# Grouped attention in an interleaved order, and one overflow block computed before the experts

**Profiler page.** The page is one execution under the profiler, slowest core; times in us unless marked ns, Lnnn a source line. Parts: engine busy times, 40 slices in busy tenths (PEclk is TensorE's granted clock), DMA queues, the critical chain, the costliest instruction groups (busy, mean ns, idle before and its releaser), DMA issues. The chain is left out here.

```text
span 1003.5 us, 17466 instructions
## 1 busy us (share of the span) xinstructions
PE 899.9 (90%) x5857; PEld 642.7 (64%) x5864; DVE 669.8 (67%) x1572; ACT 420.8 (42%) x1134; POOL 375.3 (37%) x279
## 2 busy tenths in 40 slices
PE   2899989999889995868899979999999949999997
PEld 2687744444478873744378647777777727778786
DVE  5899968889689988876377698787767531222221
ACT  2566641000146555752455336565655512122222
POOL 1776403333476732506545503333333430111111
PEclk9999999999899997987999999999999969999999
DMA  6100079999400007202356392311110149534200
GB/s 210 59 1 0 1 199 306 319 313 311 170 1 1 0 1 190 87 0 92 112 169 203 91 332 73 112 54 51 51 51 26 43 157 318 190 110 141 93 12 20
DMA packets 87259, 117.17 MB, mean 117 GB/s; under 512 B 12464, under 2 KB 75949, under 8 KB 86781
## 3 DMA queue, kind: packets, MB, share of 16 engines
q1 hardware_dynamic: 77455, 88.15, 29.1%
q10 hardware_dynamic: 4408, 15.46, 4.4%
q0 software_dynamic: 5328, 12.70, 3.5%
HBM read 68.08 MB, written 50.16 MB: 118 GB/s over the span
## 5 line engine op out<-in xcount | busy, mean ns | idle before, releaser
L1016 PE MATMUL psum<-m_W,lnT 128*128 128x512 f32 x256 | 114.2, 598 | 0.7 <-DVE acc L928 0.7
L410 POOL TENSOR_TENSOR prob<-prob,a_rden 128x1232 f32<-128x1232 f32 x30 | 67.5, 2249 | 58.4 <-DVE a_rden L506 58.4
L1016 PEld LDWEIGHTS psum<-m_W,lnT 128*128 128x128 f32 x256 | 47.2, 190 | 59.0 <-issue 56.5
L2907 ACT ACTIVATE prob<-psum,x_b 128x320 f32<-128x320 f32 x64 | 33.7, 527 | 117.1 <-PE psum L2963 117.1
L2574 PE MATMUL psum<-g_VW,pT 128*128 128x256 f32 (+1 forms) x320 | 72.5, 382 | 1.6 <-ACT pT L2461 1.5
L1001 POOL TENSOR_TENSOR m_masked<-m_rel,m_mrow 128x1232 f32<-128x1232 f32 x16 | 41.8, 2614 | 82.9 <-DMA masked_bias<-m_masked 62.0
L2769 POOL DMA_INDIRECT out_x<-x_yt,x_X x20 | 19.8, 991 | 135.3 <-DVE x_yt L2846 135.3
L2574 PEld LDWEIGHTS psum<-g_VW,pT 128*128 128x128 f32 (+1 forms) x320 | 59.5, 190 | 11.2 <-issue 3.7
L2232 POOL TENSOR_TENSOR g_qr<-g_t 128x1024 f32<-128x1024 f32 x15 | 35.4, 2359 | 71.1 <-DVE g_t L2305 71.1
L2239 POOL TENSOR_TENSOR prob<-prob,g_rden 128x1232 f32<-128x1232 f32 x15 | 33.7, 2247 | 67.6 <-DVE g_rden L2340 67.6
L2524 PE MATMUL psum<-g_Wq,lnT 128*128 128x512 f32 x128 | 58.0, 596 | 0.7 <-ACT lnT L2435 0.7
(11 more groups left out here) (464 smaller groups left out, 2235.6 us busy)
## 6 DMA issues: line engine op xcount, KB each, us to landing
routed_rows<-hole SPq DMA_DIRECT2D x8, 2210.0 KB, 33.5
masked_bias<-m_masked ACTq DMA_DIRECT2D x16, 616.0 KB, 7.5
g_bias<-masked_bias SPq DMA_DIRECT2D x16, 616.0 KB, 3.8
m_xb<-routed_rows SPq DMA_DIRECT2D x39, 130.0 KB
m_rel<-in_rel_bias ACTq DMA_DIRECT2D x8, 616.0 KB, 9.6
expert_rows<-hole SPq DMA_DIRECT2D x1, 4680.0 KB, 32.4
g_early_w<-in_L_ffn_w SPq DMA_DIRECT2D x8, 512.0 KB, 4.6
g_early_w<-in_L_ffn_w SPq DMA_DIRECT2D x4, 1024.0 KB, 5.9
```

The source lines that it names most:

```text
L410: nc.gpsimd.tensor_tensor(heads(c.prob[b]), heads(c.prob[b]), rden[b][:, :].unsqueeze(2).to_broadcast([P, H, SK]), ALU.mult).then_inc(norm ...
L1016: last = nt.matmul(c.ps[p][:, :], c.lnT[b][:, k * P:(k + 1) * P], W[:, k, p * 512:(p + 1) * 512], start=(k == 0), stop=(k == KC - 1))
```

**Timings so far.**

| | before |
|---|---|
| median of 3 runs | 1004.54 us (1004.16 to 1007.02) |
| profiled execution: time / span | 1005.3 / 1003.5 us |
| PE busy over the span | 899.9 us (90%) |
| attention of this layer, about | 572 to 803 us of the span |
| routing and scatters of the last four tiles | 803.4 to 825.0 us |
| eight experts | 825.0 to 968.3 us |
| overflow blocks, to the end | 968.3 to 1003.5 us |

**Task.**

```python
# grouped attention: 16 heads of 64 over 77 context rows, 4 key/value heads, rotary positions
Q = _apply_rope((q @ Wq) split in heads, cos_q, sin_q)
scores = jnp.einsum('bhqd,bhkd->bhqk', Q, K) * scale + rel_pos_bias[:, rel][None]
x = x + (softmax(where(mask, scores, -1e9)) @ V) @ Wo
# experts: E = 8, C = 320 places each, D = 256, H = 1024; x is normalised first
eid = jnp.argmax(softmax(xf @ router_w + router_b), axis=-1)
rank = (cumsum(onehot)[arange(N), eid] - 1)
valid = rank < C
y = relu(buf @ w1 + b1) @ w2 + b2             # of the expert, for rows with a place
yov = relu(xf @ ow1 + ob1) @ ow2 + ob2        # of one shared network, for all others
x = x + where(valid, y[eid, pos], yov)
```

**Modification.** In the attention, the PE's step is split: the queries are multiplied in two halves, the probabilities transposed and multiplied in three parts, and these pieces alternate. The rotation runs a step earlier (tile t+2 in step t), the normalised rows are transposed for t+3, the transposes share two PSUM banks, other groups of tiles are normalised together, and fewer dummy matmuls (`keep_warm`) are issued.

In `moe3`, block 0 of the overflow is reserved for rows of the first twelve tiles; the overflow of the last four is placed from block 1 on where block 0 is not full (`free`, `start`). The block is loaded and computed after the first twelve tiles' scatters, ahead of the first expert; the overflow weights are loaded at the start of the stage. Nine dummy matmuls before the first expert are dropped.

```diff
@@ slots
-    chain(nv.tensor_tensor(slotf, slotf, over, ALU.subtract))
+    chain(nv.scalar_tensor_tensor(out=slotf, in0=slotf, scalar=free, in1=over, op0=ALU.subtract, op1=ALU.subtract))
...
@@ attn_gqa, vector
         def step(t, q):
             b = q % 2
-            if inside(t + 1):
-                rope(t + 1, 1 - b)
             if inside(t):
                 shift(t, q)
...
             route(t)
+            if inside(t + 2):
+                rope(t + 2, b)
...
             if inside(t):
                 sums(t, b)
...
@@ attn_gqa, tensor, step
+            early = t in (-1, 0)
+            if inside(t + 1) and not early:
+                q_transpose(t + 1, 1 - b)
+            if inside(t + 2):
+                queries(t + 2, b, 0)
...
-                prob_transpose(t - 1, 1 - b)
+                prob_transpose(t - 1, 1 - b, 0)
+            if inside(t + 2):
...
+                queries(t + 2, b, 1)
+            if inside(t + 1) and early:
+                q_transpose(t + 1, 1 - b)
+            if inside(t - 1):
+                prob_transpose(t - 1, 1 - b, 1)
...
-                output(t - 1, 1 - b)
-            if inside(t + 2):
-                lnT(t + 2, b)
-            if inside(t + 1):
-                q_transpose(t + 1, 1 - b)
+                output(t - 1, 1 - b, 0)
+                prob_transpose(t - 1, 1 - b, 2)
             route(t)
-            if inside(t + 2):
-                queries(t + 2, b)
+            if inside(t - 1):
+                output(t - 1, 1 - b, 1)
+            if inside(t + 3):
+                lnT(t + 3, 1 - b)
+            if inside(t - 1):
+                output(t - 1, 1 - b, 2)
             back(t)
-            if t == NT - 2:
-                keep_warm(c, c.ps[0], 10)
+        step(-3, 1)
         step(-2, 2)
-        keep_warm(c, c.ps[0], 12)
+        keep_warm(c, c.ps[0], 6)
@@ moe3, sync
-            sp.wait_ge(c.scat, 16 * NT)
+            sp.wait_ge(c.scat, 16 * LAST)
+            sp.dma_start(Xe[:, :], xd[OV0:OV0 + P, :]).then_inc(s["first_in"], 16)
+            sp.wait_ge(s["scat"], 16 * (NT - LAST))
             load_x(0)
@@ moe3, vector
+            nv.tensor_scalar(start[:, :], free[:, 0:1], 0.0, float(OV0), ALU.max, ALU.add)
...
-            chain(nv.tensor_scalar(nbf[:, 0:1], nbf[:, 0:1], float(OV0), None, ALU.add))
+            chain(nv.tensor_tensor(nbf[:, 0:1], nbf[:, 0:1], start[0:1, :], ALU.add))
...
-            nv.tensor_scalar(nbi[:, :], nbf[:, 1:2], 2.0, None, ALU.max).then_inc(s["nb_ok"], 1)
+            nv.tensor_scalar(nbi[:, :], nbf[:, 1:2], 3.0, None, ALU.max).then_inc(s["nb_ok"], 1)
...
+            over_normal(0)
+            over_copy(0)
             normal_rows(0)
             x_copy(0)
+            over_finish(0)
@@ moe3, tensor
-            pe.wait_ge(c.scat, 16 * NT)
-            keep_warm(c, c.ps[3], 9)
+            over_transpose(0)
+            pe.wait_ge(s["ow_in"], 16 * (KC + 1))
+            over_step(0)
             x_transpose(0)
             for e in range(E3):
...
+            over_step(1)
             pe.wait_ge(s["nb_ok"], 1)
-            with pe.Fori(1, nb) as n:
+            nb = pe.value_load(nbi[0:1, 0:1], min_val=3, max_val=OVB)
+            with pe.Fori(2, nb) as n:
                 over_step(n)
```

More of the change, by code:

```diff
@@ L1144, in first_expert, with slots @@
     return nv.tensor_tensor(tiles(hot), tiles(tmp), wide(first), ALU.is_equal)
-def slots(c, dve, r, u, ranks, chain, read, nth=1):
+def slots(c, dve, r, u, ranks, chain, read, nth=1, free=0.0, start=float(E3 * CAP)):
     nv = c.nc.vector
@@ L1159, in slots @@
     chain(nv.scalar_tensor_tensor(out=slotf, in0=c.first[:, ones8], scalar=-float(CAP), in1=rank, op0=ALU.mult, op1=ALU.add))
-    chain(nv.tensor_tensor(slotf, slotf, over, ALU.subtract))
+    chain(nv.scalar_tensor_tensor(out=slotf, in0=slotf, scalar=free, in1=over, op0=ALU.subtract, op1=ALU.subtract))
     chain(nv.scalar_tensor_tensor(out=slotf, in0=rank, scalar=float(CAP), in1=slotf, op0=ALU.is_lt, op1=ALU.mult))
-    return nv.scalar_tensor_tensor(out=r.slot[:, ones8], in0=slotf, scalar=float(E3 * CAP), in1=over, op0=ALU.add, op1=ALU.add)
+    return nv.scalar_tensor_tensor(out=r.slot[:, ones8], in0=slotf, scalar=start, in1=over, op0=ALU.add, op1=ALU.add)
 def pe_logits(c, r, u, bank):
@@ L1208, in pe_earlier_ranks @@
     for shift in shifts:
-        pe_count(c, r, u, bank, shift, max(lo, shift), min(lo + wide, lo + shift), start=shift == shifts[0])
+        last = pe_count(c, r, u, bank, shift, max(lo, shift), min(lo + wide, lo + shift), start=shift == shifts[0])
+    if wide > n:
+        for j in range(lo):
+            last = c.nc.tensor.matmul(bank[:, wide * 8:(wide + 1) * 8], r.onesb, r.ohb[:, j * 8:(j + 1) * 8],
+                                      start=False, stop=True, skip_group_check=True)
+    return last
 def pe_ranks(c, r, u, bank):
@@ L2156 @@
 LOGITS_AT, RANKS_AT = HALF + 4, HALF + 5
+NORM_GROUPS = [(0, 1), (1, 4), (4, 7), (7, 11), (11, 16)]
+NORM_OF = [k for k, (lo, hi) in enumerate(NORM_GROUPS) for _ in range(lo, hi)]
+COLLECT_AT = {-2: (4, 5, 6), 1: (7,), 2: (8,), 3: (9, 10), 4: (11,), 5: (12,), 6: (13,), 7: (14, 15)}
+VARIANCE_AT, INVERSE_AT = {0: 2, 3: 3, 7: 4}, {1: 2, 4: 3, 8: 4}
 def attn_gqa(c, d):
@@ L2227, in step @@
             b = q % 2
-            if inside(t + 1) and t + 1 >= 1:
-                i = t + 1
+            if inside(t + 2) and t >= 1:
+                i = t + 2
                 pool.wait_ge(s["roped"], i + 1)
@@ L2253, in add_experts @@
         def add_experts(tiles):
-            dve.wait_ge(c.back_in[GROUP_OF[tiles[-1]]], 16 * 2)
+            for k in sorted({GROUP_OF[i] for i in tiles}):
+                dve.wait_ge(c.back_in[k], 16 * 2)
             for o in range(2):
@@ L2262, in add_experts @@
                 stats = nv.bn_stats(bst_of(c, i), xt(c, tile(i)))
-            if tiles[-1] + 1 == TILE_GROUPS[GROUP_OF[tiles[-1]]][1]:
+            if tiles[-1] + 1 in [hi for _, hi in NORM_GROUPS]:
                 chain(stats)
@@ L2383, in places, with finished, collect @@
                 slots(c, dve, r, 1, c.ps[0], chain, s["r_pre_read"], 2).then_inc(s["r_slot_ok"], 1)
+        def finished(i):
+            residual(i, i % 2)
+            dve.wait_ge(s["x_ok"], i + 1)
+            nv.tensor_copy(c.gap[:, i % 2:i % 2 + 1], c.ones[:, 0:1])
+            stats = nv.bn_stats(bst_of(c, i), xt(c, tile(i)))
+            if i + 1 in (HALF, HALF + 4):
+                chain(stats)
+                variance(group_of((i + 1 - HALF) // 4)[1], s["r_ve_ok"])
+        def collect(t):
+            if t in COLLECT_AT:
+                add_experts(COLLECT_AT[t])
+            if t > 0 and t in VARIANCE_AT:
+                variance(slice(*NORM_GROUPS[VARIANCE_AT[t]]), s["ve_ok"])
         def step(t, q):
             b = q % 2
-            if inside(t + 1):
-                rope(t + 1, 1 - b)
             if inside(t):
                 shift(t, q)
[L2391 to L2394, removed]
+            if t in INVERSE_AT:
+                inverse(INVERSE_AT[t])
+            if t > 0:
+                collect(t)
             route(t)
+            if inside(t + 2):
+                rope(t + 2, b)
+            if t == -2:
+                collect(t)
+            if t == 0:
+                variance(slice(*NORM_GROUPS[VARIANCE_AT[t]]), s["ve_ok"])
             if inside(t):
@@ L2398, in step @@
             if inside(t - 1):
[L2399 to L2409, removed]
+                finished(t - 1)
             places(t)
-        for t in range(-1, NT + 1):
+        for t in range(-2, NT + 1):
             step(t, t % 4)
@@ L2441, in qT_copy, with exps, pT_copy @@
                 na.activation(qT[b][:, u * 512:(u + 1) * 512], ring[u][:, :], ACT.Copy).then_inc(s["qT_ok"], 1)
-        def exps(t, b):
+        def exps(t, b, first, last):
             rest = c.prob[b][:, FUSED * SK:HB * SK]
             act.wait_ge(s["links"], 2 * t + 1)
-            for h in range(FUSED):
-                if h == 2:
+            for h in range(first, last):
+                p = c.prob[b][:, h * SK:(h + 1) * SK]
+                ins = na.activation(p, p, ACT.Exp, bias=c.mx[:, h:h + 1], accum_out=c.den[:, h:h + 1])
+                if h == FUSED - 1:
+                    ins.then_inc(s["fused_ok"], 1)
+                if h == OPENING - 1:
                     act.wait_ge(s["shifted"], t + 1)
                     na.activation(rest, rest, ACT.Exp).then_inc(s["exp_ok"], 1)
[L2450 to L2465, removed]
+        def pT_copy(i, b, u):
+            if u == 0:
+                wait(act, s["y_ps"], i - 1)
+            act.wait_ge(s["pT_ps"], i * 3 + (u + 1))
+            if u < 2:
+                ins = na.activation(c.pT[b][:, u * 512:(u + 1) * 512], ring[u][:, :], ACT.Copy)
+            else:
+                na.activation(c.pT[b][:, 8 * P:9 * P], ring[0][:, 0:P], ACT.Copy)
+                ins = na.activation(c.pT[b][0:LASTB, 9 * P:10 * P], ring[0][0:LASTB, P:2 * P], ACT.Copy)
+            ins.then_inc(s["pT_ok"], 1)
```

(186 more changed lines are left out.)

85 lines of the change are left out of this document (37 added, 48 removed).

**After the run.** The edit saved 0.71% of the run time.

The changed kernel takes 997.70 us (median of 15 runs, 994.51 to 1005.47) where the kernel before takes 1006.28 us (15 runs, 1001.44 to 1009.80). The ratio, taken over all of these runs and not between the two medians (which lie 8.6 us apart), is 0.9929, with a 95% interval of 0.9911 to 0.9946: 7.1 us faster, between 5.4 and 9.0.

The account below looks back on a forecast made before the run. The PE was taken to bound both the attention and the tail. From 1004.5 us, minus 5 for the attention and 3.8 for the tail, it came to 995.7, predicted as 996 us, range 988 to 1004.

Parts of the forecast that it names:

- attention 5: Whole attention: the new order gains 5 us, after some cost for new dependences through two shared PSUM banks.
- tail 3.8: Overflow blocks behind the experts: one block less saves 7.3 us, a first expert 3.5 us later takes part back.
- The block costs 7.3 us in the tail, and one goes: Tail behind the experts: three marker intervals in 22.0 us give 7.3 us a block; one of four moves ahead.
- The way to the slow side: Attention and tail: shared banks add 8 us, block 0 not full adds 3.5; about 1016 us; chance of slower 0.10.
- The early block costs 3.5 us: Ahead of the experts: block starts at 815 us after its scatters and load, takes 11 us, delays first expert 3.5 us.
- The low clock: Stretch ahead of the first expert: clock 0.60 of full, eight dummy matmuls take 3.62 us; block put at 11 us.
- The attention gains 5 us, 2 in the steps and the rest at both ends: Attention: about 0.2 us a step, some 2 us in all; start and end 4 to 5 us; 5 counted after dependence costs.
- The ends: Start and end of the attention: half the PE's idle time and about 1 us of dummy matmuls, 4 to 5 us.

Follow-up runs that it names:

- second comparison: The changed kernel again, unaltered, against the kernel before, beside the kernels with only one part of the change: 998.07 us, 0.9933 (0.9905 to 0.9961).

**Why the prediction held in its total and not in its terms.**

The forecast was 996 us, 8.8 us below before (attention 5, tail 3.8); measured were 7.1 and, in a second comparison, 6.7 us. Both terms were on the large side: with the attention's order changed alone the kernel gained 2.4 us (0.4 to 4.5), with the early block alone 2.8 (0.8 to 4.8). That the 996 lies so near the measured 997.7 is in part luck, since the forecast started from 1004.5 us, the median of three runs, and before took 1006.3 in fifteen.

**What decides the outcome.** The change removes one overflow block behind the experts (7.3 us) and about 3 us of the attention, and gives back 5.2 to 5.8 us between the start of the last routing and the first expert, the stretch that the block was moved into. From the first scores to the end, two traces of the changed kernel are 5.2 and 5.8 us shorter than before; that is in the interval of the second comparison (3.9 to 9.5 us) and at the low end of the first (5.4 to 9.0). The return is the main reason why it gains 7 us and not 13, and most of it is caused by the 2 MB of overflow weights loaded beside the scatters: with these loads moved into the attention, and nothing else, the kernel took 991.98 us where the changed kernel took 998.07 beside it, the scatter that the early block waits for landed in 2.5 instead of 6.4 us, and the stretch in front of the first expert went from 27 back to 21.9 us. Without the block it takes 21.6 us in the trace of before, and 20.4 in the trace with the new attention and the old expert stage, whose routing began at the full clock; so up to 1.5 us of the return may be the block's own work.

**The block costs 7.3 us in the tail, and one goes.** Right: the time from the first expert to the end fell by 7.3 us in every run with the early block. The way to the slow side, in which block 0 isn't full and four blocks remain behind, didn't occur; three remained.

**The early block costs 3.5 us, because it starts at 815 us and runs 11 us at a low clock.** The size was off, 5.2 us in the first trace of the changed kernel, and the reason too. From its first transpose to the end of its PE work the block took 10.0 us (810.7 to 820.7), no more than assumed. But it began 14.8 us after the last routing did, where the forecast had 11.6. The step that failed is this start: the forecast has the block wait for its own scatter and load, but no term for the weights that the change loads beside them. Beside these the scatter took 6.4 us and the load 3.5, without them 2.5 and 2.1, and the block then began 9.5 us after the routing. The Trainium skill ("DMA: Bandwidth & Descriptors", Queues, rings and completion order) says that each DMA engine takes turns, a packet at a time, between the queues that have work for it; the traces fit that, though they do not show the turns: the scatters are in GpSimd's queue and the weights in SyncE's, and the median landing of all sixteen scatters is 3.5 us with the weights beside some of them and 2.6 us without (longest 7.5 and 3.6).

**The low clock.** It is real: the block's 32 first matmuls took 5.25 us at a granted clock of 0.71, against 3.7 us in the tail, where it was 0.98; that is 1.5 us. It isn't what cost most: with the weights loaded during the attention these matmuls took 5.67 us at 0.66 and the stretch was still 21.9 us. What a block at full clock would give stays open, since 24 dummy matmuls ahead of it left the clock at 0.69 inside it.

**The attention gains 5 us, 2 in the steps and the rest at both ends.** The total was too high (2.9 to 3.7 us from the first scores to the last routing in the traces; 2.4 us timed alone, between 0.4 and 4.5), and its make-up wrong. The steps gave more than 2: together the fifteen from the first to the last scores are 4.9 us shorter. A steady step saves 0.41 us where the idle time had offered about 0.2. The forecast took the busy time of the PE as its limit, 61.4 of 62.3 us in five steps, but ends of matmuls are modelled, and a part of a wait can lie inside a group's duration: the transposes of the probabilities and the wait for their copies take 1.44 us in one piece, of which the trace shows 0.18 us as idle, and 1.09 us when they are spread. In the middle of the attention this came to nothing all the same, since two steps took 13.4 us, 1.0 us more than before, for the most part because a normalisation waits its turn on the ScalarE: seven steps took 87.1 us instead of 87.2. The gain is in the last six, in which tiles are routed, with 75.3 us instead of 79.1. That is 0.6 us a step; why more than 0.4 stays open, but one of them has also lost 1.9 us of dummy matmuls and is 0.7 us shorter. The ends gave nothing together. From the first matmul to the first scores both orders took 12.8 us where the clock was full and 14.2 to 14.5 where it was not; the first two steps are 1.1 us shorter (23.3 against 24.3; in two other traces of the new order 0.3); and from the last scores to the routing the last tile, with no query work left to hide its copies behind, takes 20.75 us instead of 19.48.

**The difference ahead of the change.** In the first pair of traces 5.6 us fall in front of the attention, and it would have been easy to credit them to the change. They are not its: the same changed kernel started its attention at 575.0 us in one trace and 579.6 in another, and the old order at 580.6 and, with the early block behind it, at 575.5.

**What to carry to other kernels.**

Work moved into a gap brings its loads along, and these compete with whatever the gap was waiting for: a gap in which the engine idles because small transfers are in flight is a bad place for large ones, so load early or price the transfers with the loads beside them. Where the PE looks full, compare the starts of the same work in two orders; its busy share can hide short waits. Then add up all the steps, since a few slow ones can undo what the steady one shows. And align two traces at the start of the changed code before crediting a difference in span.

**What the hardware showed that I had not expected.**

The granted clock didn't follow the PE's work closely. Behind 24 dummy matmuls it was 1.00 over 3.55 us in which the PE worked 0.44 us, and then 0.69 on average over 5.44 us in which it worked without a pause. In two runs of the changed kernel the first 6.7 and 5.8 us of the last routing had clocks of 0.65 and 1.00, and the attention's first eight query matmuls took 3.70 us in three traces and 5.03 to 5.40 us in four, in kernels of either order, with the same dummies and nearly the same wait ahead of them. The Trainium skill ("TensorE: Matmul & The Clock Gate", What's actually happening) says that the array is throttled by default and that activity releases it; the rise under the dummies agrees, and that a burst can meet the low clock right behind a stretch at the full one is what these runs add.
